# Maximum pass of two attention layers on three 32-row tiles of TensorE, three pieces at a time

## Chip, cores and metric

The kernel runs on one core of a Trainium2 chip. The metric is the device time of one execution in microseconds (us). The kernel before takes 1723.74 us (median of three runs, 1720.43 to 1726.5).

## What is computed

Four blocks follow each other on 2048 rows of 128 features: a Mamba block, an attention with a mixture of 16 experts behind it, a second attention, and a mixture of 8 experts with a shared one. The change touches the two attentions alone. Each is causal, with 16 heads of 8 features:

```python
scores = jnp.einsum('bhqd,bhkd->bhqk', q, k)
causal = jnp.tril(jnp.ones((s, s), bool))
scores = jnp.where(causal, scores, neg)
attn = jax.nn.softmax(scores, axis=-1)
ctx = jnp.einsum('bhqk,bhkd->bhqd', attn, v)
```

The inputs are float32. The softmax needs, for each query row, a number close to the largest score, which is subtracted before the exponential.

## The kernel before, in words

Attention works head by head. Queries and keys are each split into three 16-bit parts (`s.parts`), stored to DRAM (`q_parts`, `k_parts`), and loaded back as 72 rows, 9 products of a part of q with a part of k, 8 features each. There are two such copies per head: `s.mq`/`s.mk` for the maximum pass (query rows on the partitions of the result), and `s.eq`/`s.ek` for the scores (key rows on the partitions, with three more rows that hold the negated row maximum, so K is 75).

The maximum pass has 34 pieces per head (`MAX_PIECES`), 40 matmuls in all (L1126). A piece fills one bank of `psum_b`, which is a ring of NB = 4 banks. VectorE reads each piece in turn: 512 unmasked columns by a reduction (L1406), a block on the diagonal by a masked one (L1403). After the last piece of a head five small VectorE operations split the negated maximum (L1459 to L1463), TensorE turns it (L1130, the piece called `maxrow`), VectorE copies it (L1465), and SyncE sends it through DRAM into `s.eq`.

The score pass of a head has 36 pieces (L1138, on the diagonal with a mask matmul, L1141), each in one of LOOK = 3 banks of `psum_a`; ScalarE takes the exponential (L1315). The context (L1157) has 10 sets per head, each of 8 or 12 float32 matmul instructions of 32 output rows that go to four column tiles; ScalarE reads a chunk when it is complete (L1306). Every second head also has a `sum` (L1167) and a `turn` (L1174), which pass through the ring too.

`step_order` writes out TensorE's order for one head in 36 slots. A slot holds one score piece three ahead, then the ring pieces that are due, then the context set of that slot. VectorE's time per piece spreads the pieces: the pieces 17 to 33 of the next head in the first half of the step, `maxrow`, and the pieces 0 to 16 of the head after it (written with a prime below, as 0') in the second half. So one or two pieces stand between two score pieces nearly everywhere, each matmul in program order. `ring_wait(at)` waits until VectorE has read all pieces up to at - 4.

Ahead of the loop the prologue computes q, k and v by chunks of 512 columns, spreads the parts of head 0 with selector matmuls (L1038, 8 rows deep) into `s.mq`/`s.mk`, and runs the first pieces of head 0 early (L1053). `FIRST_RING` follows: the rest of head 0 and 17 pieces of head 1, before any score.

Of the 16 heads of a layer, the steps of heads 0 to 13 carry 34 pieces each, that of head 14 carries 17, that of head 15 none.

Of the kernel before, what the change touches and what calls it, by code (L numbers as in the profile page):

```python
# [12 lines left out]
P = 128  # L13
# [14 lines left out]
ROWS = 9 * HD  # L28
E0, F0, CAP = 16, 512, 2 * (T // 16)
# [8 lines left out]
def program(nc, a, out):  # L38

    with ExitStack() as ctx:  # L40
# [33 lines left out]
        spread_rows = sb("spread_rows", [HD, 2, 3, 9 * HD], BF16)  # L74
# [152 lines left out]
        def constants_pool(e):  # L227
# [31 lines left out]
            blocks = spread_rows[:, :, :, :].rearrange("p w i (r j d) -> p w i r j d", r=3, d=HD)  # L259
            for w in range(2):  # L260
                for i in range(3):
                    e.tensor_copy(blocks[:, 0, i, i, :, :] if w == 0 else blocks[:, 1, i, :, i, :],
                                  ident_bf[0:HD, 0:HD].unsqueeze(1).to_broadcast([HD, 3, HD])).then_inc(consts_ready, 1)
        SPREADS = 19
# [374 lines left out]
        def step_order(first=False, turns=False, maxima=True, early=True, scores=True):  # L639
# [7 lines left out]
            order = []  # L647
# [5 lines left out]
            total = sum(vector_time(x) for x in queue)  # L653
            done = 0
            for t in range(NSC):
# [13 lines left out]
            return order + queue  # L669

        def ring_of(order):
            return [x for x in order if x[0] in ("max", "maxrow", "sum", "turn")]
# [82 lines left out]
        def attention(L, x_in, norm, w_cols, wt_raw):  # L755
# [27 lines left out]
            s.q_dram = nc.dram_tensor(f"q_parts{L}", [NH, 3, HD, T], BF16).ap()  # L783
# [147 lines left out]

        def att_sync(e, s):
            for c in range(NC):
                cols = slice(c * CW, (c + 1) * CW)
                e.wait_ge(s.qk_split, c + 1)
                for i in range(3):
                    e.dma_start(s.q_dram[:, i, :, cols], s.parts[:, 0, i, cols]).then_inc(s.parts_stored, 16)
                for i in range(5):
                    e.dma_start(s.k_dram[:, i, :, cols], s.parts[:, 1, i % 3, cols]).then_inc(s.parts_stored, 16)
            e.wait_ge(s.parts_stored, 8 * NC * 16)  # L940
            e.wait_ge(s.pool_set, 1)

            def load(q, k, h, b, done):
                for r in range(3):
                    e.dma_start(q[24 * r:24 * r + 24, b, :],
                                s.q_dram[bass.ds(h, 1), :, :, :].rearrange("a i d t -> (a i d) t")).then_inc(done, 16)
                    e.dma_start(k[24 * r:24 * r + 24, b, :],
                                s.k_dram[bass.ds(h, 1), r:r + 3, :, :].rearrange("a i d t -> (a i d) t")).then_inc(done, 16)
# [7 lines left out]
            def step(h, b, load_max=True):  # L956

                e.wait_ge(s.context_done, NS_H * (h + 1))
                load(s.eq, s.ek, h + 1, 1 - b, s.e_loaded[1 - b])
                maxrow(h + 1, 1 - b)  # L960
                if load_max:
                    load(s.mq, s.mk, h + 3, 1 - b, s.m_loaded[1 - b])

            load(s.mq, s.mk, 1, 1, s.m_loaded[1])
            e.wait_ge(rows_made, 2 * NC * (s.L + 1))
            load(s.eq, s.ek, 0, 0, s.e_loaded[0])
            maxrow(0, 0)
            load(s.mq, s.mk, 2, 0, s.m_loaded[0])
# [3 lines left out]
            for h in range(NH - 4, NH - 1):  # L972
                step(h, h % 2, load_max=h + 3 < NH)
# [52 lines left out]
        def att_pe(e, s):  # L1026
# [6 lines left out]
            def spread(out_rows, w, c):  # L1033
# [3 lines left out]
                for i in range(3):  # L1037
                    m = e.matmul(out_rows, spread_rows[0:HD, w, i, :], s.parts[0:HD, w, i, c * CW:(c + 1) * CW], start=(i == 0), stop=(i == 2))  # L1038
                return m

            def early_piece(x):
# [6 lines left out]
                if kind == "rows":  # L1048
                    spread(early_bank(at)[0:ROWS, :], k, c).then_inc(early_filled, 1)
                else:  # L1050
                    e.wait_ge(rows_made, s.L * 2 * NC + 2 * (c + 1))
                    for i, c, width, place in MAX_PIECES[k][0]:
                        m = e.matmul(early_bank(at)[:, place:place + width], s.mq[0:ROWS, 0, i * P:(i + 1) * P],  # L1053
                                     s.mk[0:ROWS, 0, c * CW:c * CW + width], start=True, stop=True)
# [1069 lines left out]
```

## Time and profile before

| | |
|---|---|
| time, median of three runs | 1723.74 us |
| span of the profiled execution | 1721.0 us |
| busy: TensorE matmul / VectorE / ScalarE / GpSimd | 1485.9 / 1259.4 / 939.4 / 440.4 us |
| mean granted TensorE clock | 0.917 |
| score loop of the first attention | about 409 to 836 us |
| score loop of the second attention | about 1068 to 1494 us |

The profile is one execution. Its own device time isn't given beside the span; the median lies 2.7 us above the span, and the three runs lie 6 us apart. "Busy" for TensorE is a modelled value, since its matmuls overlap. A group of rows names line, engine, operation, result and operand, and the idle time of the engine just before it with the engine that ended it.

### The profile page before, as it was taken

The numbers are of one execution on the slowest core, as the hardware profiler recorded it, in microseconds if no ns is written. First come the engines' busy times: TensorE is split into PE (matmuls) and PEld (weight loads), VectorE is DVE, ScalarE is ACT, GpSimd is POOL, SyncE is SP. The second block draws the span as 40 slices with busy tenths as digits, with TensorE's granted clock in tenths as the row PEclk, the third lists the DMA queues.
The fourth block names the chain that finished last, engine by engine and source line by source line (L and its number), as shares of the span: only waits on it lengthen the run. The fifth ranks groups of instructions, "written<-read, shape, count | busy, mean of one in ns | idle before, by whom it ended". The sixth has DMA issues, their size and how long they took to land.

```text
span 1721.0 us, 29297 instructions
## 1 busy us (share of the span) xinstructions
PE 1485.9 (86%) x8521; PEld 686.7 (40%) x8522; DVE 1259.4 (73%) x2865; ACT 939.4 (55%) x1851; POOL 440.4 (26%) x304
## 2 busy tenths in 40 slices
PE   6757566789999999999639568999999999889998
PEld 3222122332334443443338432434434433356665
DVE  7699999678888888885282258888888888044444
ACT  3743323253777777777613251877777777641221
POOL 6479979321101011010135450000110101100000
PEclk9888999976999999999859865999999999979999
DMA  3112212041211112110073243111121111000001
GB/s 79 40 49 84 75 62 87 0 121 34 57 44 42 46 38 56 42 42 15 32 218 63 52 100 82 37 50 43 42 56 42 42 42 29 1 19 19 19 18 34
DMA packets 64436, 88.42 MB, mean 51 GB/s; under 512 B 13656, under 2 KB 47648, under 8 KB 64224
## 3 DMA queue, kind: packets, MB, share of 16 engines
q1 hardware_dynamic: 62320, 83.37, 17.1%
q0 software_dynamic: 2048, 4.20, 1.8%
q8 instruction: 35, 0.57, 0.1%
q14 instruction: 33, 0.27, 0.1%
HBM read 74.36 MB, written 13.17 MB: 51 GB/s over the span
## 4 chain that ended last, share of the span: by engine, by line
PE 70%; DVE 19%; ACT 6%; POOL 2%; issue 2%; DMA 1%; DVEq 0%; SPq 0%; POOLq 0%; ACTq 0%
PE psum_a L1157 17%; PE psum_a L1138 16%; PE psum_b L1126 13%; DVE arena L589 6%; DVE arena L556 4%; PE psum_a L1920 4%; PE psum_b L1920 4%; PE psum_b L1929 2%; ACT psum_a L480 2%; POOL arena L1672 2%; PE psum_a L1929 2%; PE psum_a L1141 2%; DVE extra L1406 2%; PE psum_a L309 2%; ACT arena L1315 1%
## 5 line engine op out<-in xcount | busy, mean ns | idle before, releaser
L1315 ACT ACTIVATE arena<-psum_a 128x512 f32<-128x512 f32 (+3 forms) x1280 | 594.2, 538 | 139.0 <-PE psum_a L1138 72.8
L1406 DVE TENSOR_REDUCE extra<-psum_b 128x1 f32<-128x512 f32 x768 | 487.5, 683 | 56.3 <-PE psum_b L1126 51.3
L1138 PE MATMUL psum_a<-arena 75*128 75x512 bf16 (+3 forms) x1280 | 418.0, 354 | 3.3 <-ACT arena L1315 2.1
L1126 PE MATMUL psum_b<-arena 72*128 72x512 bf16 (+2 forms) x1234 | 400.4, 362 | 3.3 <-DVE extra L1406 2.3
L1157 PE MATMUL psum_a<-arena,extra 128*32 128x512 f32 (+5 forms) x2944 | 313.4, 509 | 1.8 <-ACT arena L1315 1.4
L1403 DVE CUSTOM_DVE_ANT_0 extra<-psum_b,mask_q 128x128 bf16<-128x128 f32 (+3 forms) x512 | 225.0, 486 | 44.6 <-PE psum_b L1126 28.8
L1138 PEld LDWEIGHTS psum_a<-arena 75*128 75x128 bf16 x1280 | 119.3, 98 | 281.5 <-ACT arena L1315 206.6
L1002 POOL TENSOR_TENSOR arena<-arena 128x512 f32<-128x512 f32 x64 | 81.4, 1272 | 400.3 <-ACT arena L1306 269.5
L294 POOL TENSOR_TENSOR arena<-arena,extra 128x1024 f32<-128x1024 f32 x48 | 170.7, 3570 | 41.4 <-DVE arena L589 29.2
L1126 PEld LDWEIGHTS psum_b<-arena 72*128 72x128 bf16 x1234 | 114.5, 99 | 105.0 <-DVE extra L1406 13.9
L1157 PEld LDWEIGHTS psum_a<-arena,extra 128*32 128x32 f32 x2944 | 82.3, 108 | 120.1 <-ACT arena L1315 52.2
L1306 ACT ACTIVATE arena<-psum_a 128x512 f32<-128x512 f32 x128 | 76.4, 597 | 94.6 <-PE psum_a L1157 94.6
L987 POOL COPY extra<-arena 128x128 f32 (+1 forms) x32 | 9.5, 301 | 414.3 <-PE psum_a L1157 414.3
L394 PE MATMUL psum_b<-arena,ident 128*128 128x512 f32 x192 | 100.6, 662 | 16.3 <-DVE arena L566 10.9
L1141 PE MATMUL psum_a<-mask_k,ident_bf 128*128 128x128 bf16 x512 | 100.7, 223 | 0.0
L480 ACT ACTIVATE psum_a<-arena,a_neg 128x1024 f32<-128x1024 f32 x32 | 35.8, 1118 | 108.6 <-DVE arena L589 108.6
L384 PE MATMUL psum_a<-arena,select 96*128 96x512 bf16 x64 | 20.3, 399 | 69.8 <-DVE arena L556 68.8
L556 DVE TENSOR_TENSOR arena<-arena,psum_a 128x2048 f32<-128x2048 f32 x32 | 72.4, 2262 | 1.8 <-PE psum_a L384 1.8
L1920 PE MATMUL psum_a<-arena 128*128 128x512 f32 x144 | 67.2, 611 | 0.0
L394 PEld LDWEIGHTS psum_b<-arena,ident 128*128 128x128 f32 x192 | 39.8, 212 | 63.0 <-issue 45.0
L1920 PE MATMUL psum_b<-arena 128*128 128x512 f32 x144 | 64.8, 593 | 0.0
L1141 PEld LDWEIGHTS psum_a<-mask_k,ident_bf 128*128 128x128 bf16 x512 | 51.0, 100 | 31.9 <-issue 1.6
(321 smaller groups left out, 1734.2 us busy)
## 6 DMA issues: line engine op xcount, KB each, us to landing
arena<-q_parts SPq DMA_DIRECT2D x186, 96.0 KB
arena<-k_parts SPq DMA_DIRECT2D x186, 96.0 KB
extra<-c_rows SPq DMA_DIRECT2D x32, 512.0 KB, 3.6
arena<-in_L_ffn_fc_w_dram SPq DMA_DIRECT2D x32, 256.0 KB, 5.4
k_parts<-arena SPq DMA_DIRECT2D x40, 128.0 KB, 2.4
q_parts<-arena SPq DMA_DIRECT2D x24, 128.0 KB, 2.4
arena<-in_L_ffn_w_dram SPq DMA_DIRECT2D x24, 128.0 KB, 2.2
expert_outputs<-arena SPq DMA_DIRECT2D x16, 128.0 KB, 1.8
```

The source lines that it names most:

```text
L294: e.tensor_tensor(hc[step % 2][m], hs[step % 2][:, m, :], c_rows[step % NCB], ALU.mult).then_inc((hc0_done, hc1_done)[m], 1)
L394: i = e.matmul(psum_b[:, m * HALF + c * CW:m * HALF + (c + 1) * CW], ident[:, :], hc[step % 2][m][:, c * CW:(c + 1) * CW], start=(step % N ...
L556: e.tensor_tensor(dBu[step % 2], du[:, :, h * HALF:(h + 1) * HALF], psum_a[:, 0:HALF].unsqueeze(1).to_broadcast([P, NM, HALF]), ALU.mult). ...
L589: e.tensor_tensor_scan(hs[step % 2][:, m, :], (dA0, dA1[step % 2])[m], dBu[step % 2][:, m, :], start, ALU.mult, ALU.add).then_inc(scan_don ...
L1126: m = e.matmul(ps[:, at:at + width], s.mq[0:ROWS, b, i * P:(i + 1) * P], s.mk[0:ROWS, b, c * CW:c * CW + width], start=True, stop=True)
L1138: m = e.matmul(score_bank(p)[:, at:at + width], s.ek[0:ROWS + 3, b, j * P:(j + 1) * P], s.eq[0:ROWS + 3, b, (c + 1) * CW - width:(c + 1) * ...
L1141: m = e.matmul(score_bank(p)[:, at:at + P], ident_bf[:, :], mask_k[:, :], start=False, stop=True)
L1157: m = e.matmul(context_bank[32 * g:32 * g + 32, left:right], s.vs[:, b, j, :], probabilities(s, b, kind, quad, k, CW)[:, left:right], star ...
L1315: m = e.activation(probabilities(s, b, kind, quad, k, width), score_bank(p)[:, at:at + width], ACT.Exp)
L1403: m = e.tensor_tensor_reduce(unread[:, at:at + length], ps[:, at:at + length], mask_q[:, 2 * CW - length:], 1.0, NEG, ALU.add, ALU.max, s. ...
L1406: m = e.tensor_reduce(s.mpart[:, i, c:c + 1], ps[:, at:at + length], AX.X, ALU.max)
L1920: i = e.matmul(ps[:, (KH * m + k) * CW:(KH * m + k + 1) * CW], w[:, b, k * P:(k + 1) * P], xfT[:, c * CW:(c + 1) * CW], start=True, stop=True)
```

## The change

The maximum pass uses only parts 0 and 1 of q and k: four products, 32 rows (TILE_ROWS). These 32 rows are stored three times (COPIES) at partitions 0, 32 and 64 of `s.mq` and `s.mk`, so `MAX_ROWS` is 96. Three successive pieces form a group, called "burst" in the order; the first piece takes copy 0, the second copy 1, the third copy 2, each in its own bank of the ring. One wait stands ahead of a burst, for all three banks. The planner places a burst behind a context set when it is due by the count of VectorE's time, and elsewhere only when it would fit in whole. The prologue and `FIRST_RING` use copy 0 alone, one piece at a time. The scores keep their 75 rows.

```diff
+COPIES, TILE_ROWS = 3, 4 * HD
+MAX_ROWS = COPIES * TILE_ROWS
...
+            groups = []
+            for x in queue:
+                if x[0] == "max" and groups and groups[-1][0][0] == "max" and len(groups[-1]) < COPIES:
+                    groups[-1].append(x)
+                else:
+                    groups.append([x])
...
+            slots = NSC if early else 3 * NSC // 5
+            order, done = [], 0
             for t in range(NSC):
                 p = t + LOOK
                 if p < NSC or scores:
                     order.append(("scores", p % NSC, p // NSC))
-                while queue and done < total * (t + 1) / (NSC if early else 3 * NSC // 5):
-                    done += vector_time(queue[0])
-                    order.append(queue.pop(0))
...
+                behind_context = t in SET_SLOT
+                due = total * (t + 1) / slots
+                while groups and (done < due if behind_context else done + group_time(groups[0]) < due or groups[0][0][0] == "maxrow"):
+                    group = groups.pop(0)
+                    done += group_time(group)
+                    order += [group[0]] if group[0][0] != "max" else [("burst", [(n, ahead) for _, n, ahead in group], 0)]
...
+        Q_ORDER = (2, 0, 1, 0)
+        MAX_LOADS = 4 * COPIES * 16
...
-                for i in range(3):
-                    e.dma_start(s.q_dram[:, i, :, cols], s.parts[:, 0, i, cols]).then_inc(s.parts_stored, 16)
+                for i, part in enumerate(Q_ORDER):
+                    e.dma_start(s.q_dram[:, i, :, cols], s.parts[:, 0, part, cols]).then_inc(s.parts_stored, 16)
...
+            def load_max(h, b):
+                for r in range(COPIES):
+                    for j in range(2):
+                        rows = slice(TILE_ROWS * r + 2 * HD * j, TILE_ROWS * r + 2 * HD * (j + 1))
+                        e.dma_start(s.mq[rows, b, :],
+                                    s.q_dram[bass.ds(h, 1), 1 + j:3 + j, :, :].rearrange("a i d t -> (a i d) t")).then_inc(s.m_loaded[b], 16)
+                        e.dma_start(s.mk[rows, b, :],
+                                    s.k_dram[bass.ds(h, 1), 3 * j:3 * j + 2, :, :].rearrange("a i d t -> (a i d) t")).then_inc(s.m_loaded[b], 16)
...
-                for i in range(3):
-                    m = e.matmul(out_rows, spread_rows[0:HD, w, i, :], s.parts[0:HD, w, i, c * CW:(c + 1) * CW], start=(i == 0), stop=(i == 2))
+                for i in range(2):
+                    m = e.matmul(out_rows, spread_rows[0:HD, w, i, :], s.parts[0:HD, w, i, c * CW:(c + 1) * CW], start=(i == 0), stop=(i == 1))
...
+            def max_piece_of(b, n, k, copy):
+
+                rows = slice(TILE_ROWS * copy, TILE_ROWS * (copy + 1))
+                for i, c, width, at in MAX_PIECES[k][0]:
+                    m = e.matmul(ring(n)[:, at:at + width], s.mq[rows, b, i * P:(i + 1) * P], s.mk[rows, b, c * CW:c * CW + width],
+                                 start=True, stop=True)
                 m.then_inc(s.ring_filled, 1)
...
+                    elif what == "burst":
+                        if (0, 2) in k:
+                            e.wait_ge(s.m_loaded[b], MAX_LOADS * (pair + 1 + b))
+                        ring_wait(first_piece(kind, pair, b) + idx + len(k) - 1)
+                        for copy, (n, after) in enumerate(k):
+                            max_piece_of((b + after) % 2, phase(kind, b) + idx + copy, n, copy)
+                        idx += len(k)
```

Worked out from `step_order`, TensorE's order for one full head is, with S for score pieces, C for context sets, B for bursts and, in every second head, SUM and TURN:

```
S3 S4 S5 C0 B(17,18,19) B(20,21,22)
S6 S7 S8 C1 S9 S10 S11 [SUM] B(23,24,25) S12 C2 B(26,27,28)
S13 S14 S15 C3 B(29,30,31) S16 S17 [TURN] S18 S19 C4 B(32,33,0')
S20 S21 S22 S23 C5 B(1') MAXROW B(2',3',4')
S24 S25 S26 C6 S27 S28 S29 S30 C7 B(5',6',7') B(8',9',10')
S31 S32 S33 S34 C8 B(11',12',13') S35 S0 S1 S2 C9 B(14',15',16')
```

The memsets and copies that make `spread_rows` on GpSimd become 12 small copies in place of 6. A load of the maximum rows is 12 DMAs in place of 6.

## Rows read from the trace of the kernel before

**Rows 1.** The page's chain of work that ended last, shares by line.

```profile
PE psum_a L1157 17%; PE psum_a L1138 16%; PE psum_b L1126 13%; DVE arena L589 6%; DVE arena L556 4%; PE psum_a L1920 4%; PE psum_b L1920 4%; PE psum_b L1929 2%; ACT psum_a L480 2%; POOL arena L1672 2%; PE psum_a L1929 2%; PE psum_a L1141 2%; DVE extra L1406 2%; PE psum_a L309 2%; ACT arena L1315 1%
```

**Rows 2.** A window in the score loop: busy time per engine, clock, DMA.

```profile
688.00:731.00 43.00, 43.00 (x314) 17.15 (x307) 37.90 (x111) 33.49 (x71) 4.11 (x4) 1.00 0.16 42
```

**Rows 3.** Chain from 590 to 650 us, by line, and one piece.

```profile
by line: PE psum_a L1157 33.7%; PE psum_a L1138 33.0%; PE psum_b L1126 28.4%; PE psum_a L1141 3.1%; PE psum_b L1167 1.7%; PE psum_b L1174 0.7%; PE psum_b L1130 0.3%
...
600.47 0.32 PE psum_a L1138
```

**Rows 4.** ScalarE's timeline (start, length, what, idle): last context reads.

```profile
440.14 0.60 ACT L1306 ACTIVATE arena<-psum_a 128x512 f32<-128x512 f32 x1 [0.69 <-PE psum_a L1157]
...
786.83 0.60 ACT L1306 ACTIVATE arena<-psum_a 128x512 f32<-128x512 f32 x1 [0.69 <-PE psum_a L1157]
...
814.93 0.60 ACT L1306 ACTIVATE arena<-psum_a 128x512 f32<-128x512 f32 x1 [0.26 <-PE psum_a L1157]
...
836.01 0.60 ACT L1306 ACTIVATE arena<-psum_a 128x512 f32<-128x512 f32 x1 [1.19 <-PE psum_a L1157]
```

**Rows 5.** TensorE's timeline: context on column tiles, and full float32 matmuls (L1920).

```profile
599.40 1.07 PE L1157 MATMUL psum_a<-arena,extra 128*32 128x512 f32 x8
600.40 0.39 PE L1138 MATMUL psum_a<-arena 75*128 75x512 bf16 x1
...
1599.44 3.60 PE L1920 MATMUL psum_a<-arena 128*128 128x512 f32 x8
```

**Rows 6.** VectorE's timeline: reads of 512, the split, two masked pieces, maxrow.

```profile
607.48 3.27 DVE L1406 TENSOR_REDUCE extra<-psum_b 128x1 f32<-128x512 f32 x5
...
612.88 0.22 DVE L1459 TENSOR_REDUCE extra<-extra 128x16 f32<-128x64 f32 x1
...
614.02 0.42 DVE L1403 CUSTOM_DVE_ANT_0 extra<-psum_b,mask_q 128x256 bf16<-128x256 f32 x1
...
615.40 0.21 DVE L1465 COPY extra<-psum_b 48x128 bf16<-48x128 bf16 x1
```

**Rows 7.** Timeline at 605 us: a ring matmul and the read that waited.

```profile
605.26 0.38 PE L1126 MATMUL psum_b<-arena 72*128 72x512 bf16 x1
...
605.68 0.69 DVE L1406 TENSOR_REDUCE extra<-psum_b 128x1 f32<-128x512 f32 x1 [0.20 <-PE psum_b L1126]
```

**Rows 8.** ScalarE's timeline: eight exponentials on end.

```profile
603.78 3.88 ACT L1315 ACTIVATE arena<-psum_a 128x512 f32<-128x512 f32 x8
```

**Rows 9.** TensorE's timeline, first layer: its wait for the split and what follows.

```profile
803.41 0.26 PE L1130 MATMUL psum_b<-ident_bf,extra 128*128 128x128 bf16 x1 [1.31 <-DVE extra L1463]
...
806.86 0.75 PE L1157 MATMUL psum_a<-arena,extra 128*32 128x320 f32 x12
```

**Rows 10.** The same in the second layer.

```profile
1462.40 0.22 PE L1130 MATMUL psum_b<-ident_bf,extra 128*128 128x128 bf16 x1 [1.31 <-DVE extra L1463]
...
1464.42 0.75 PE L1157 MATMUL psum_a<-arena,extra 128*32 128x320 f32 x12
```

**Rows 11.** Windows of 1 us at these two places.

```profile
804.00:805.00 1.00, 1.00 (x8) 0.00 (x0) 0.00 (x0) 0.00 (x0) 0.00 (x0) 0.50 0.12 28
...
1463.00:1464.00 1.00, 1.00 (x11) 0.21 (x3) 0.00 (x0) 0.32 (x1) 0.00 (x0) 1.00 0.06 12
```

**Rows 12.** SyncE's timeline: first and last of six loads of the maximum rows.

```profile
617.45 0.31 SPq L945 DMA_DIRECT2D arena<-q_parts  x1
...
619.74 0.30 SPq L947 DMA_DIRECT2D arena<-k_parts  x1
```

**Rows 13.** Timeline of the prologue: three spreading matmuls, then VectorE waiting.

```profile
379.33 1.49 PE L1038 MATMUL psum_b<-arena,spread_rows 8*72 8x512 bf16 x3
...
381.55 0.29 DVE L1403 CUSTOM_DVE_ANT_0 extra<-psum_b,mask_q 128x128 bf16<-128x128 f32 x1 [1.42 <-PE psum_b L1053]
```

**Rows 14.** GpSimd's timeline: copies that make the selectors, next wait.

```profile
22.13 1.28 POOL L262 COPY spread_rows<-ident_bf 8x24 bf16<-8x24 bf16 x6
...
36.27 0.60 POOL L273 CAST arena<-arena 32x512 bf16<-32x512 f32 x1 [11.98 <-ACT arena L416]
```

More of the change, by code:

```diff
@@ L652, in step_order, with group_time @@
                 queue.insert(min(found + 2, len(queue)), ("maxrow", 0, 1))
-            total = sum(vector_time(x) for x in queue)
-            done = 0
+            groups = []
+            for x in queue:
+                if x[0] == "max" and groups and groups[-1][0][0] == "max" and len(groups[-1]) < COPIES:
+                    groups[-1].append(x)
+                else:
+                    groups.append([x])
+            def group_time(group):
+                return sum(vector_time(x) for x in group)
+            total = sum(group_time(group) for group in groups)
+            slots = NSC if early else 3 * NSC // 5
+            order, done = [], 0
             for t in range(NSC):
@@ L668, in step_order @@
                         order.append(("context", n, 0))
-            return order + queue
-        def ring_of(order):
-            return [x for x in order if x[0] in ("max", "maxrow", "sum", "turn")]
+                behind_context = t in SET_SLOT
[4 more added lines that the diff above has]
+                    order += [group[0]] if group[0][0] != "max" else [("burst", [(n, ahead) for _, n, ahead in group], 0)]
+            assert not groups
+            return order
+        def ring_of(order):
+            ring = []
+            for what, k, ahead in order:
+                if what == "burst":
+                    ring += [("max", n, after) for n, after in k]
+                elif what in ("maxrow", "sum", "turn"):
+                    ring.append((what, k, ahead))
+            return ring
         PAIRS = NH // 2
@@ L1052, in early_piece @@
                     for i, c, width, place in MAX_PIECES[k][0]:
-                        m = e.matmul(early_bank(at)[:, place:place + width], s.mq[0:ROWS, 0, i * P:(i + 1) * P],
-                                     s.mk[0:ROWS, 0, c * CW:c * CW + width], start=True, stop=True)
+                        m = e.matmul(early_bank(at)[:, place:place + width], s.mq[0:TILE_ROWS, 0, i * P:(i + 1) * P],
+                                     s.mk[0:TILE_ROWS, 0, c * CW:c * CW + width], start=True, stop=True)
                     m.then_inc(early_filled, 1)
@@ L1189, in step @@
                         context(h, b, k)
-                    else:
-                        if what == "max" and ahead == 2 and k == 0:
-                            e.wait_ge(s.m_loaded[b], 96 * (pair + 1 + b))
+                    elif what == "burst":
[5 more added lines that the diff above has]
+                        idx += len(k)
+                    else:
                         ring_wait(first_piece(kind, pair, b) + idx)
```

75 lines of the change are left out of this document (37 added, 38 removed).

## Prediction

> **What bounds the kernel now.** I read the page's chain first. The maximum pass's matmuls (L1126) are 13% of the whole time on it, beside 17% for the context and 16% for the scores [rows 1]: 1721.0 x 0.13 = 224 us of TensorE work, nearly all in the two score loops. The windows inside a loop show TensorE busy all of the time at full clock, VectorE 37.90 of 43 us (88%) and ScalarE 33.49 (78%) [rows 2]. The chain from 590 to 650 us is TensorE alone [rows 3]. So TensorE sets the loop, with VectorE 12% behind it.
>
> A head takes (786.83 - 440.14) / 13 = 26.67 us; the last head, with no maximum pass, takes 836.01 - 814.93 = 21.1 us and is ScalarE's [rows 4]. Of the 26.67 us the maximum matmuls hold 28.4%, 7.6 us [rows 3]; all other TensorE work is 19.1 us. VectorE needs 0.88 x 26.67 = 23.5 us. So even maximum matmuls that cost nothing could bring a head to some 23.5 to 24 us and no lower.
>
> **What the change removes and adds on TensorE.** It removes the 40 separate matmuls, 7.6 us a head, and adds 12 bursts, 11 with three pieces and one with a single piece. The trace of before has no row tiles. The nearest row is the context, where four column tiles run side by side: 8 instructions in 600.40 - 599.40 = 1.00 us, while 8 of the same length on the full array take 3.60 us [rows 5]. One instruction streams for 0.43 us (3.60 / 8 = 0.45 less its share of the tail), so two rounds of four tiles are 0.86 us, and the tiles cost 0.14 us beyond their streams. A burst is one stream of 0.22 us and that 0.14: 0.36 us. Behind the burst the first full-array matmul holds the chain 0.32 us in place of 0.22 [rows 3]; behind a context that 0.10 is paid today too, so it is new only for the three bursts that stand elsewhere or split a full-mode stretch. Bursts: 12 x 0.36 + 3 x 0.10 = 4.6 us. Bounds for one burst: 0.25 (little beyond one stream) and 0.50 (a changeover of 0.14 more); I take 0.36, from the context, the one row with tiles side by side.
>
> The Trainium skill (TensorEngine Tiling, Key Properties) says that a change of the tiling mode drains TensorE, which agrees with the 0.10 us above. The same skill (TensorE: Matmul & The Clock Gate, Measured speedup vs the span model) gives 3.07 times for four row tiles of 512 columns; by an estimate from that page a burst of three would cost about 0.28 us, and the sum below would fall by 12 x 0.08 x 28 = 27 us. No run so far shows it.
>
> **Where the order makes TensorE wait.** The ring has four banks and a burst takes three, so the burst behind another needs the first two pieces of that other to be read. Between two bursts with work in between this costs nothing: the score pieces and the context take about 2 us, as long as three reads of 3.27 / 5 = 0.65 us [rows 6]. But the written order has three places where the next burst follows with too little between.
> - C0, B(17,18,19), B(20,21,22): the first read starts 0.42 us after the matmul [rows 7], two reads take 1.27 us, a semaphore about 0.1; less the burst's own 0.36, TensorE waits 1.43 us.
> - C7, B(5'..7'), B(8'..10'): the same with a masked read, 1.5 us.
> - B(32,33,0'), ..., B(1'), MAXROW, B(2'..4'): piece 1' must be read, and VectorE first reads 32 and 33 (1.27), splits (614.02 - 612.88 = 1.14) and reads 0' and 1' (615.40 - 614.02 = 1.38) [rows 6]. With the fill and a semaphore that is 4.3 us from the start of the burst; TensorE's own work meanwhile (S20 to S23, C5, B(1'), MAXROW) is 3.1 us: it waits 1.2 us.
>
> Together 4.1 us a head, where it now waits nowhere. In program order the score pieces stand behind each of these waits. ScalarE has three pieces and a context read in hand, about 2.1 us at 3.88 / 8 = 0.49 us a piece [rows 8], while context, two bursts and the wait take some 3.1 us. So it runs dry for about 1 us three times a head, and after that TensorE meets it. A score piece may start when the exponential three pieces earlier is done. Set down in program order with 0.22 us a piece and 0.49 us an exponential, one head has these waits: S12 0.4, S19 0.05, S23 0.1, S29 and S30 0.4, S34 0.2, S2 0.15; 1.3 us in all (bounds 0 and 2.5). Between C5 and C8 no burst is placed for two contexts, so VectorE runs dry there too, for about 1.8 us: its spare 12% is spent.
>
> **The sum.** One full head: 19.1 + 4.6 + 4.1 + 1.3 = 29.1 us, 2.4 us more than now. There are 14 such heads in each layer: 28 x 2.4 = +67 us. Head 14 has bursts singly except one pair ahead of MAXROW; its wait for the split grows from 1.31 us [rows 9, 10] to about 3, of which ScalarE's slack hides most: +0.5 us a layer. Head 15 and `FIRST_RING` (VectorE's own pace) are as before.
>
> **The clock.** The trace has two equal waits of 1.31 us of TensorE, one in each layer [rows 9, 10]. After the first the granted clock was 0.50 (1.2 GHz), after the second 1.00 (2.4 GHz) [rows 11]; from the end of the wait to the same context 3.45 us passed against 2.02. So a wait of this size costs 1.43 us more in one case of two. The change makes 84 of them. At one in two, with a third of the loss lying where TensorE would meet ScalarE anyway, that is 84 x 0.5 = +42 us; bounds 0 and 84 x 1.43 = 120.
>
> **Small parts.** Spreading takes two matmuls for three: at some 0.43 us each (1.49 for three, with the tail), two of them ahead of the VectorE that waits 1.42 us for TensorE [rows 13]: -1 us a layer. The row copies on ScalarE have the same columns, so the same time. Loads: 6 more DMAs at (619.74 - 617.45) / 5 = 0.46 us, 2.8 us of SyncE's queue per head [rows 12]. Queued behind them is the score load of the next head, which waits for a context that ends 6 us after the last of them today; the maximum rows are wanted a head later. In the prologue the 12 loads end near 386 us where head 1's pieces come near 398. One more store per chunk (about 0.65 us) lies beside VectorE's work. Nothing for all of these, and up to 3 us a layer if SyncE ran late. Six more selector copies at 1.28 / 6 us fit into the 11.98 us for which GpSimd waits next [rows 14].
>
> All: 1723.7 + 67 + 1 + 42 - 2 = 1832 us; I say 1832. The profiled span is 1721.0, so the sum on it would be 1829.
>
> **Rivals.**
> - *The waits are covered (faster).* Place: the three pairs. If bursts cost 0.25 and VectorE reads a little sooner (waits 3.6 in all) and ScalarE never runs dry, a head is 19.1 + 12 x 0.25 + 0.3 + 3.6 = 26.0, and 28 x -0.7 = -20 us: 1704 us. It decides as soon as bursts, waits and ScalarE's gaps sum to less than the 7.6 us removed; mine sum to 10.0. For it: VectorE has 12% to spare, and the planner spreads bursts by its time. Against it: four banks can't hold two bursts, and a matmul stream alone is 0.22 us.
> - *Row tiles don't run side by side (more slowly still).* Three streams, 0.66 + 0.14 = 0.80 us a burst; on 10 of 12 bursts this isn't hidden in a wait: +4.4 us a head, +123 us: 1955 us. For it: no row shows row tiles. Against it: column tiles do run together [rows 5].
> - *Every wait drops the clock.* 120 in place of 42: 1910 us. For it: one case of two did. Against it: the other did not.
> - *It balances.* Waits 3.0, bursts 4.3: 26.7 us a head, about 1724 plus or minus 5.
>
> **How the numbers follow.** Forecast 0.63, covered waits 0.10, balance 0.05, clock always 0.12, no concurrency 0.10. The forecast's own range is 1765 (no clock loss, bursts 0.30) to 1895. The range leaves out most of the covered case and of the serial one: 1735 to 1940. A measurement here can tell about 0.3% (5 us) from no change. Faster by more 0.10, within 0.05, slower by more 0.85.
>
> **What would show it.** In the profile after: maximum matmuls in threes with starts a few hundredths apart (right) or 0.2 us apart (the serial rival); TensorE idle 1.2 to 1.5 us three times a head until VectorE's L1406 or L1403; ScalarE's and VectorE's waits for TensorE grown; heads near 29 us; the granted clock in the loop below 1.00. The forecast is wrong if VectorE is busy over 95% of a head, or if TensorE's waits for VectorE sum to less than 3 us a head.

## The result and the profile after

The changed kernel takes 1895.76 us (median of four runs, 1889.52 to 1905.11) against 1722.09 us before: a ratio of 1.1013, 95% interval 1.0978 to 1.1048. It is 10% slower. The forecast was 1832 us with a range of 1735 to 1940, slower with a chance of 0.85. The side and the range held; of the 174 us that were lost, the forecast had 110 (1832 - 1722).

The page of the changed kernel: the granted clock in 40 slices, the chain, and the groups of the loop (L1361 is L1315 of before, L1452 and L1449 are L1406 and L1403, L1162 is L1126, L1195 and L1176 are the context and the scores):

```profile
PEclk9888899858898898888859766989979988969999
...
PE 57%; DVE 25%; ACT 9%; issue 5%; POOL 2%; DMA 1%; DVEq 0%; SPq 0%; ACTq 0%; POOLq 0%
PE psum_a L1195 15%; PE psum_a L1176 13%; PE psum_b L1162 7%; DVE extra L1452 6%; DVE arena L595 5%; ACT arena L1361 5%; DVE arena L562 4%; PE psum_a L1966 3%; PE psum_b L1966 3%; DVE extra L1449 3%; PE psum_b L1975 2%; ACT psum_a L486 2%; POOL arena L1718 2%; PE psum_a L1975 2%; PE psum_a L1179 1%
...
L1361 ACT ACTIVATE arena<-psum_a 128x512 f32<-128x512 f32 (+3 forms) x1280 | 578.6, 543 | 346.6 <-PE psum_a L1176 277.1
L1449 DVE CUSTOM_DVE_ANT_0 extra<-psum_b,mask_q 128x128 bf16<-128x128 f32 (+3 forms) x512 | 225.5, 487 | 148.5 <-PE psum_b L1162 143.3
L1162 PE MATMUL psum_b<-arena 32*128 32x512 bf16 (+3 forms) x1234 | 184.5, 392 | 119.7 <-DVE extra L1452 89.2
```

Beside [rows 1]: the maximum matmuls fell from 13% of the chain to 7%, which is 224 us to 133 us. But TensorE's share as a whole fell from 70% to 57%, VectorE's unmasked reads went from 2% to 6%, and every engine waits more. ScalarE's idle time ahead of the exponentials went from 139.0 to 346.6 us, 277.1 of it until a score matmul; VectorE's ahead of its masked reads from 44.6 to 148.5 us. The busy times of VectorE and ScalarE are as before. Nothing of their work grew; they wait.

ScalarE's timeline, the last context read of heads 0 and 13 in the first layer, to be set beside [rows 4]:

```profile
446.80 0.60 ACT L1352 ACTIVATE arena<-psum_a 128x512 f32<-128x512 f32 x1 [1.24 <-PE psum_a L1195]
...
873.30 0.60 ACT L1352 ACTIVATE arena<-psum_a 128x512 f32<-128x512 f32 x1 [1.34 <-PE psum_a L1195]
```

(873.30 - 446.80) / 13 = 32.8 us a head, where it was 26.67. In the second layer it is 32.5. Two whole heads from the windows view, beside [rows 2]: an even one (with `sum` and `turn`) and an odd one.

```profile
677.49:707.95 30.46, 25.30 (x204) 8.58 (x201) 24.04 (x66) 20.37 (x44) 1.53 (x2) 1.00 0.16 46
1448.62:1483.02 34.40, 29.59 (x192) 8.87 (x189) 23.01 (x62) 20.57 (x45) 4.09 (x4) 0.80 0.15 41
```

The even head ran at full clock and took 30.46 us, 2.9 more than the 27.54 us of its like before. The odd one, which has less to do, ran at a mean clock of 0.80 and took 34.40 us. An odd head before took 25.92 us. So two losses lie on each other: one that is there at full clock, and one that the clock adds.

Where the first comes from, in the timeline of the first of these heads, from C0 to the piece S6:

```profile
678.47 1.06 PE L1195 MATMUL psum_a<-arena,extra 128*32 128x512 f32 x8
...
679.46 0.39 PE L1162 MATMUL psum_b<-arena 32*128 32x512 bf16 x3
...
679.89 1.88 DVE L1452 TENSOR_REDUCE extra<-psum_b 128x1 f32<-128x512 f32 x3 [0.33 <-PE psum_b L1162]
...
681.23 0.39 PE L1162 MATMUL psum_b<-arena 32*128 32x128 bf16 x4 [1.38 <-DVE extra L1452]
...
681.56 0.82 PE L1176 MATMUL psum_a<-arena 75*128 75x512 bf16 x3
...
682.06 1.57 ACT L1361 ACTIVATE arena<-psum_a 128x512 f32<-128x512 f32 x3 [1.78 <-PE psum_a L1176]
```

The other two long waits of the same head, at MAXROW and at C7, and a score matmul that waits for ScalarE:

```profile
696.02 0.40 PE L1162 MATMUL psum_b<-arena 32*128 32x128 bf16 x5 [1.06 <-DVE extra L1449]
...
702.22 0.40 PE L1162 MATMUL psum_b<-arena 32*128 32x512 bf16 x4 [1.54 <-DVE extra L1452]
...
703.63 0.39 PE L1176 MATMUL psum_a<-arena 75*128 75x512 bf16 x1 [0.26 <-ACT arena L1361]
```

The three matmuls on three row tiles take 0.39 us together, as long as one of them alone, and the next full matmul follows a burst by 681.56 - 681.23 = 0.33 us: a burst is cheap, as forecast. Between the two bursts TensorE stands still for 1.38 us until VectorE has read two pieces. The same head has waits of 1.06 us at MAXROW, 1.54 us at C7, and a short one of 0.30 us at B(26,27,28). ScalarE, with no new score, stands for 1.78 us behind the wait at C0 (start 682.06), 1.64 us behind that at MAXROW and 2.59 us behind that at C7.

The second comes right behind such waits. Windows of 1 us in the odd head; the columns are the busy times of TensorE, its loads, VectorE, ScalarE, GpSimd, then the granted clock:

```profile
1451.00:1452.00 1.00, 0.01 (x2) 0.00 (x0) 0.96 (x2) 0.35 (x1) 0.47 (x1) 1.00 0.74 193
1452.00:1453.00 1.00, 0.62 (x6) 0.28 (x7) 0.96 (x3) 0.00 (x0) 0.79 (x1) 1.00 0.46 102
1453.00:1454.00 1.00, 1.00 (x12) 0.51 (x12) 1.00 (x5) 0.86 (x2) 0.00 (x0) 0.71 0.00 0
...
1459.00:1460.00 1.00, 1.00 (x8) 0.23 (x5) 0.12 (x1) 0.60 (x1) 0.00 (x0) 0.50 0.00 0
1460.00:1461.00 1.00, 1.00 (x9) 0.40 (x11) 1.00 (x2) 0.51 (x2) 0.95 (x1) 0.88 0.00 0
```

TensorE is idle from 1451 to 1452.4, and from 1453.4 on the clock stands at 0.50 (1.2 GHz) for some 7 us; behind the one wait of [rows 9, 11] it was some 3 us. All three waits of this head were followed by such a stretch, of 7, 3 and 3 us, and none of those in the even head at full clock. How many there are shows over heads 1 to 13 of both layers:

```profile
446.80:873.30 426.50, 364.41 (x2532) 115.03 (x2529) 304.38 (x830) 265.70 (x573) 37.80 (x40) 0.87 0.15 41
1189.84:1612.76 422.92, 359.63 (x2532) 113.64 (x2529) 304.95 (x830) 265.83 (x573) 37.81 (x40) 0.88 0.15 42
```

These 26 heads hold 78 waits of 0.97 us or more for VectorE. The clock stands at 0.50 in 30 stretches, 208 us in all. Each begins within 2 us after the end of one of these waits, and they last from 3.4 to 17 us.

### The profile page after: what moved, and what is told of

The parts are those of the page before. It is cut to its first block, busy times and chain, and to the rows that moved or that the text cites. A ratio compares the mean times of both kernels' runs of the same rounds, so it can differ in the third digit from the quotient of the medians.

```text
span 1892.5 us, 29100 instructions
## 1 busy us (share of the span) xinstructions
PE 1520.7 (80%) x8506; PEld 633.3 (33%) x8506; DVE 1260.0 (67%) x2865; ACT 935.5 (49%) x1851; POOL 443.6 (23%) x310
## 4 chain that ended last, share of the span: by engine, by line
PE 57%; DVE 25%; ACT 9%; issue 5%; POOL 2%; DMA 1%; DVEq 0%; SPq 0%; ACTq 0%; POOLq 0%
PE psum_a L1195 15%; PE psum_a L1176 13%; PE psum_b L1162 7%; DVE extra L1452 6%; DVE arena L595 5%; ACT arena L1361 5%; DVE arena L562 4%; PE psum_a L1966 3%; PE psum_b L1966 3%; DVE extra L1449 3%; PE psum_b L1975 2%; ACT psum_a L486 2%; POOL arena L1718 2%; PE psum_a L1975 2%; PE psum_a L1179 1%
## 5 line engine op out<-in xcount | busy, mean ns | idle before, releaser
L1361 ACT ACTIVATE arena<-psum_a 128x512 f32<-128x512 f32 (+3 forms) x1280 | 578.6, 543 | 346.6 <-PE psum_a L1176 277.1
L1452 DVE TENSOR_REDUCE extra<-psum_b 128x1 f32<-128x512 f32 x768 | 480.8, 682 | 107.3 <-PE psum_b L1162 104.9
L1176 PE MATMUL psum_a<-arena 75*128 75x512 bf16 (+3 forms) x1280 | 392.5, 392 | 23.0 <-ACT arena L1361 17.8
L1195 PE MATMUL psum_a<-arena,extra 128*32 128x512 f32 (+5 forms) x2944 | 362.0, 579 | 1.7 <-ACT arena L1361 1.4
L1449 DVE CUSTOM_DVE_ANT_0 extra<-psum_b,mask_q 128x128 bf16<-128x128 f32 (+3 forms) x512 | 225.5, 487 | 148.5 <-PE psum_b L1162 143.3
L1162 PE MATMUL psum_b<-arena 32*128 32x512 bf16 (+3 forms) x1234 | 184.5, 392 | 119.7 <-DVE extra L1452 89.2
L1176 PEld LDWEIGHTS psum_a<-arena 75*128 75x128 bf16 x1280 | 112.0, 102 | 244.7 <-ACT arena L1361 138.6
L1162 PEld LDWEIGHTS psum_b<-arena 32*128 32x128 bf16 x1234 | 43.7, 93 | 402.6 <-DVE extra L1452 208.7
L1195 PEld LDWEIGHTS psum_a<-arena,extra 128*32 128x32 f32 x2944 | 86.3, 114 | 99.5 <-issue 55.6
L1179 PE MATMUL psum_a<-mask_k,ident_bf 128*128 128x128 bf16 x512 | 110.0, 243 | 0.0
L1517 DVE COPY arena<-psum_b 128x512 f32<-128x512 f32 x16 | 11.0, 690 | 90.9 <-PE psum_b L1205 90.9
L1179 PEld LDWEIGHTS psum_a<-mask_k,ident_bf 128*128 128x128 bf16 x512 | 56.8, 111 | 12.4 <-issue 7.5
```

Source lines behind the costliest of these rows:

```text
L1162: m = e.matmul(ring(n)[:, at:at + width], s.mq[rows, b, i * P:(i + 1) * P], s.mk[rows, b, c * CW:c * CW + width], start=True, stop=True)
L1176: m = e.matmul(score_bank(p)[:, at:at + width], s.ek[0:ROWS + 3, b, j * P:(j + 1) * P], s.eq[0:ROWS + 3, b, (c + 1) * CW - width:(c + 1) * ...
L1179: m = e.matmul(score_bank(p)[:, at:at + P], ident_bf[:, :], mask_k[:, :], start=False, stop=True)
L1195: m = e.matmul(context_bank[32 * g:32 * g + 32, left:right], s.vs[:, b, j, :], probabilities(s, b, kind, quad, k, CW)[:, left:right], star ...
L1361: m = e.activation(probabilities(s, b, kind, quad, k, width), score_bank(p)[:, at:at + width], ACT.Exp)
L1449: m = e.tensor_tensor_reduce(unread[:, at:at + length], ps[:, at:at + length], mask_q[:, 2 * CW - length:], 1.0, NEG, ALU.add, ALU.max, s. ...
```

## Experiments

**e1: the bursts placed evenly.** One line of the planner:

```diff
-                while groups and (done < due if behind_context else done + group_time(groups[0]) < due or groups[0][0][0] == "maxrow"):
+                while groups and done < due:
```

> Same bursts of three row tiles, but each is placed in the slot in which VectorE's count makes it due, so no two bursts stand side by side. Theory (the loss is the waits at the three adjacent places, and the clock that these waits lose): TensorE's waits for VectorE fall from about 4 us a head to under 1, the granted clock in the loops returns to 1.00, a head takes 19.1 + 12 x 0.33 + about 1.0 for the changeovers + 1 of waits = 25.1 us, some 1.5 us less than the kernel before: about 1680 us (1665 to 1710). Rival (row tiles themselves are the loss, by their changeovers or because they keep the clock low): heads stay above 30 us at a clock near 0.86, 1870 us or more.

Measured: 1686.16 us, a ratio to the kernel before of 0.9792 (0.9754 to 0.983). Two windows inside its loops, the chain of the first, and TensorE's waits for VectorE in the even head from 667 to 694 us:

```profile
600.00:640.00 40.00, 38.05 (x303) 12.44 (x297) 36.74 (x108) 31.58 (x67) 3.11 (x4) 1.00 0.21 55
1300.00:1340.00 40.00, 37.28 (x301) 12.57 (x299) 36.85 (x96) 30.71 (x67) 3.10 (x4) 1.00 0.26 65
...
by line: PE psum_a L1195 27.8%; PE psum_a L1176 26.1%; PE psum_b L1162 14.2%; DVE extra L1452 11.6%; issue 8.3%; DVE extra L1449 4.3%; PE psum_a L1179 2.2%; PE psum_b L1212 1.1%; DVE extra L1522 0.9%; DVEq L1499 0.7%; DVE extra L1505 0.6%;
...
673.60 0.39 PE L1162 MATMUL psum_b<-arena 32*128 32x512 bf16 x3 [0.38 <-DVE extra L1452]
...
683.15 0.40 PE L1162 MATMUL psum_b<-arena 32*128 32x128 bf16 x5 [0.33 <-DVE extra L1449]
...
689.19 0.39 PE L1162 MATMUL psum_b<-arena 32*128 32x512 bf16 x3 [0.62 <-DVE extra L1452]
```

The clock is 1.00 in both loops. The three listed are all the waits for VectorE of that head, 0.38 + 0.33 + 0.62 = 1.3 us in place of 4.3. (An odd head has two, 0.78 and 0.62 us.) Heads take 25.0 and 26.5 us, 0.9 and 1.0 us less than before. VectorE is busy for 36.74 of 40 us and TensorE for 38.05, and VectorE's reads are now 16% of the chain beside TensorE's 71%: the loop is close to both, and a head is still 1.7 us above the floor of 24 us that the prediction named. The rival falls: row tiles in bursts of three cost neither the time nor the clock. With the same bursts, the same loads and the same 32 rows, only the places differ between 1686 and 1896 us. This is the fastest version of all.

**e6: only two of the three pairs taken apart.**

```diff
             assert not groups
+            for at in range(len(order) - 3):
+                if order[at][0] == "burst" and order[at + 1][0] == "burst" and order[at + 2][0] == order[at + 3][0] == "scores":
+                    order[at + 1:at + 4] = order[at + 2:at + 4] + [order[at + 1]]
             return order
```

> The changed kernel; only the second burst of the pairs at C0 and at C7 is moved behind the next two score pieces. The pair around MAXROW stays. Theory: two of the three waits (1.38 and 1.54 us, with the exponentials that ScalarE misses behind them) shrink to a third or less, so a head at full clock falls by 2 to 2.5 us, and two thirds of the clock's loss (about 90 us in all) goes: 1895 - 60 - 60 = 1775 us (1750 to 1800). Rival (adjacency is harmless, bursts behind contexts or the burst's length are the loss): above 1860 us.

Measured: 1794.1 us (two runs, 1781.6 and 1806.6; ratio 1.043, 1.026 to 1.060). Three heads of the longer run in the windows view, and the waits for the two moved bursts in the first of them:

```profile
744.66:772.26 27.60, 23.94 (x192) 7.95 (x189) 22.80 (x62) 20.59 (x45) 4.09 (x4) 1.00 0.18 51
772.26:801.23 28.97, 25.17 (x204) 8.54 (x201) 24.06 (x66) 20.69 (x45) 1.53 (x2) 1.00 0.18 48
801.23:832.16 30.93, 27.82 (x192) 8.20 (x189) 22.89 (x62) 20.71 (x44) 4.09 (x4) 0.83 0.08 20
...
748.42 0.40 PE L1165 MATMUL psum_b<-arena 32*128 32x128 bf16 x4 [0.84 <-DVE extra L1455]
...
767.38 0.39 PE L1165 MATMUL psum_b<-arena 32*128 32x512 bf16 x4 [1.00 <-DVE extra L1455]
```

The two heads at full clock take 27.60 and 28.97 us, 1.4 and 1.5 us less than with the pairs. I had expected 2 to 2.5, with the two waits down to a third or less; they are 0.84 and 1.00 us, so a moved burst still waits for more than half of the time. The third, an odd one too, ran at a lower clock behind the MAXROW wait that remains, and took 3.3 us longer than its like. Moving two bursts by two places wins back 100 of 174 us: the places are the cause. What is left of the loss has three waits a head, the two shortened ones and the full one at MAXROW.

**e5: the order without the tiles.** The kernel before, 72 rows on the full array, with the change's planner and its wait for three banks, and with this branch in TensorE's step:

```diff
+                    elif what == "burst":
...
+                        ring_wait(first_piece(kind, pair, b) + idx + len(k) - 1)
+                        for copy, (n, after) in enumerate(k):
+                            ring_piece(h + after, (b + after) % 2, phase(kind, b) + idx + copy, ("max", n))
+                        idx += len(k)
```

> The kernel before (72 rows on the full array) with only the planner and the burst wait of the change: the same order, three matmuls of 72 rows one behind the other. It parts the order from the tiles. Theory (the order's adjacent places make TensorE wait, and these waits lose the clock, whatever the matmuls are): a head is 26.7 us of work, plus waits of about 1.2, 1.2 and 1.0 us (each shorter by the longer burst) and 1 us at ScalarE, so 30.8 us at full clock, and the clock falls below 1.00 in the loops; 1722 + 28 x 4.1 + some 40 to 90 for the clock: 1880 to 1930 us. Rival (the waits matter little, the row tiles lose the clock): clock 1.00 in the loops and at most 1850 us.

Measured: 1954.63 and 1992.69 us, so no sharp number. The trace is that of the longer run, whose mean clock was 0.855; the shorter one had 0.876, and the kernel before 0.915. TensorE's timeline with the waits of one even head, and windows around them:

```profile
780.12 0.82 PE L1146 MATMUL psum_b<-arena 72*128 72x128 bf16 x4 [0.95 <-DVE extra L1431]
...
795.98 0.83 PE L1146 MATMUL psum_b<-arena 72*128 72x128 bf16 x5 [0.97 <-DVE extra L1428]
...
802.51 0.82 PE L1146 MATMUL psum_b<-arena 72*128 72x512 bf16 x4 [1.12 <-DVE extra L1431]
...
790.00:800.00 10.00, 8.65 (x63) 3.29 (x65) 7.42 (x31) 6.91 (x16) 0.00 (x0) 1.00 0.09 26
800.00:810.00 10.00, 8.63 (x43) 2.59 (x38) 5.68 (x14) 4.15 (x9) 0.00 (x0) 0.71 0.14 35
810.00:820.00 10.00, 9.47 (x42) 2.59 (x41) 4.62 (x11) 3.59 (x10) 1.55 (x2) 0.60 0.22 59
```

The waits are there at the same three places, 0.95 us at C0, 0.97 at MAXROW and 1.12 at C7, near the expected 1.0 to 1.2. The clock is lost too: 1.00 in the stretch before 800, 0.71 and 0.60 in the two behind the third wait. The mean clock of both runs is below that of the kernel before. So the order alone, on the full array, does both kinds of harm. The time was 25 to 63 us above the upper end of what I had said; heads come to 71.66 us a pair in this trace. The clock stands at 0.50 for 223 of the 931 us of its heads 1 to 13 in both layers, and that can cost at most half of it, so a head at full clock would be at least (931 - 112) / 26 = 31.5 us where I had said 30.8. That term was low; how much of the rest is the clock isn't measured, as no head ran at full clock.

**e7: TensorE kept at work in the waits.** The order and the tiles of the change; five useless full-array matmuls where TensorE would wait, into a bank that it owns:

```diff
+                FILLERS = 5
+                steps = ORDERS[kind][b]
+                for place, (what, k, ahead) in enumerate(steps):
+                    fill = what == "burst" and place + 1 < len(steps) and steps[place + 1][0] == "burst"
...
                         for copy, (n, after) in enumerate(k):
+                            if fill and copy == len(k) - 1:
+                                for _ in range(FILLERS):
+                                    e.matmul(ring(phase(kind, b) + idx + copy), s.mq[0:MAX_ROWS, (b + after) % 2, 0:P],
+                                             s.mk[0:MAX_ROWS, (b + after) % 2, 0:CW], start=True, stop=True)
                             max_piece_of((b + after) % 2, phase(kind, b) + idx + copy, n, copy)
...
+                            if place + 1 < len(steps) and steps[place + 1][0] == "burst":
+                                for _ in range(FILLERS):
+                                    e.matmul(ring(phase(kind, b) + idx), s.mq[0:MAX_ROWS, (b + ahead) % 2, 0:P],
+                                             s.mk[0:MAX_ROWS, (b + ahead) % 2, 0:CW], start=True, stop=True)
                             maxrow_piece(h + ahead, phase(kind, b) + idx)
```

> The changed kernel with five useless full-array matmuls (96 rows, 512 columns, 0.22 us each) before the last piece of the first burst of each pair, and before MAXROW where a burst follows it; they write a bank that the following matmul overwrites. VectorE has two pieces to read meanwhile, so nothing waits for them. Theory (idle time of TensorE in the waits loses the clock): the waits of 1.38 to 1.54 us shrink to 0.3 us, the granted clock returns to 1.00, heads take about 29 and 30.5 us, and the time falls by the clock's share alone: about 1805 us (1790 to 1830). Rival (the clock is low for another reason, the tiles' light work): 1895 us or more, clock near 0.86.

Measured: 1806.54 us (two runs, 1806.09 and 1807.0; ratio 1.0502, 1.0472 to 1.0533), against an expected 1805. An odd and an even head:

```profile
618.78:647.81 29.03, 27.97 (x207) 9.47 (x204) 22.98 (x62) 20.28 (x45) 4.09 (x4) 1.00 0.18 48
647.81:678.28 30.47, 29.25 (x219) 9.97 (x216) 24.24 (x66) 20.37 (x44) 1.53 (x2) 1.00 0.17 46
```

Full clock, 29.03 and 30.47 us, and every one of the heads 1 to 13 of both layers within 0.15 us of these. 30.47 us is also what the changed kernel's own heads at full clock take (30.46), so the fillers hide wholly in the waits and change nothing but the clock. This parts the loss in two: 1806.5 - 1720.6 = 86 us (1720.6 is the kernel before, run beside e7) are the waits and what follows them at full clock, and 1895.8 - 1806.5 = 89 us are the clock. More work on TensorE makes the kernel 89 us faster. The rival, tiles as light work, falls for the bursts of three.

**e2: three pieces on one tile.**

```diff
-                            max_piece_of((b + after) % 2, phase(kind, b) + idx + copy, n, copy)
+                            max_piece_of((b + after) % 2, phase(kind, b) + idx + copy, n, 0)
```

> The changed kernel with its order and waits, but all three pieces of a burst use copy 0, so they stand on one row tile. Theory (three row tiles run side by side and a burst costs about one stream): a burst grows from 0.33 to about 0.76 us, on 10 of 12 bursts outside the waits, +3 to +4 us a head, about 1980 us (1960 to 2010). Rival (row tiles don't overlap here): no change, 1895 us.

Measured: 2300.41 us in one run, far beyond both. A burst at full clock, the full matmul behind it, and heads 1 to 13 of the first layer:

```profile
704.12 0.82 PE L1162 MATMUL psum_b<-arena 32*128 32x512 bf16 x3
...
704.87 0.39 PE L1176 MATMUL psum_a<-arena 75*128 75x512 bf16 x1
...
460.90:1069.77 608.87, 577.96 (x2530) 161.81 (x2529) 308.94 (x830) 270.80 (x572) 37.67 (x40) 0.61 0.11 29
```

The burst holds TensorE for 704.87 - 704.12 = 0.75 us where three tiles take 0.33: that part of the theory holds, and row tiles do run side by side. With the clock of the changed kernel that would be some 1980 us, as expected. The further 320 us go with a lower clock: its mean is 0.707 over the execution against 0.856, and 0.61 and 0.62 over heads 1 to 13 of the two layers against 0.87 and 0.88. No run sizes the two apart. The waits can't explain that clock by their length: the order is the same and the waits are shorter than in the changed kernel, 0.53 to 0.95 us, yet whole heads stand at 0.50.

**e3: one piece at a time on one tile.**

```diff
-                if x[0] == "max" and groups and groups[-1][0][0] == "max" and len(groups[-1]) < COPIES:
+                if x[0] == "max" and groups and groups[-1][0][0] == "max" and len(groups[-1]) < 1:
...
+                while groups and done < due:
```

> The maximum pass on 32 rows, one piece at a time on copy 0, each in the slot in which it is due, nearly the order of the kernel before. It measures the changeover between tile and full array by itself. Theory (0.10 us for a changeover, TensorE bound, clock 1.00): some 30 separated pieces a head at 0.10 us more each, +3 us a head, about 1806 us (1790 to 1840). Rival (a changeover costs nothing of its own, the 0.10 us belongs to the context's float32): about 1722 us. A third (0.2 us each way): 1900 us or more.

Measured: 2166.21 us in one run. TensorE alternating at full clock, and three windows:

```profile
704.98 0.39 PE L1162 MATMUL psum_b<-arena 32*128 32x512 bf16 x1
705.30 0.39 PE L1176 MATMUL psum_a<-arena 75*128 75x512 bf16 x1
705.62 0.39 PE L1162 MATMUL psum_b<-arena 32*128 32x128 bf16 x2
```

```profile
700.00:800.00 100.00, 100.00 (x609) 31.38 (x609) 76.00 (x202) 69.56 (x137) 8.39 (x9) 1.00 0.16 42
1190.50:1205.00 14.50, 14.50 (x56) 4.03 (x55) 7.75 (x17) 6.75 (x15) 0.00 (x0) 0.50 0.20 43
...
1236.22:1766.41 530.19, 530.19 (x1846) 118.18 (x1848) 242.29 (x601) 217.84 (x418) 27.96 (x30) 0.50 0.10 25
```

Each change between tile and full array costs 0.10 us, both ways: 0.32 us from start to start in place of 0.22. Heads at full clock take 31.49 and 32.89 us, 5.5 us over before, 0.17 us for each of the 33 pieces; I had counted one of the two ways. And the second loop starts at 1190.5 us at a clock of 0.50 and stays there until 1766, for some 575 us, with TensorE busy in all of it. In the first loop heads 3 to 13 ran at full clock.

**e9: full-array work added to e3**, one useless matmul ahead of each piece:

```diff
+                if fill:
+                    e.matmul(ring(n), s.mq[0:MAX_ROWS, b, 0:P], s.mk[0:MAX_ROWS, b, 0:CW], start=True, stop=True)
                 for i, c, width, at in MAX_PIECES[k][0]:
```

> e3 (pieces of 32 rows one at a time on one row tile) with one useless full-array matmul (96 rows, 512 columns) ahead of each piece, written to the same bank and overwritten. e3 ran some 530 us of the second loop at a granted clock of 0.50 with TensorE never idle. Theory A (single 32-row tiles are what the clock counts as light work): the added full-array work lifts the clock to 1.00 in both loops, a head is 31.5 + 34 x 0.22 = 39 us, and the time is about 1722 + 28 x 12.3 = 2070 us, less than e3 in spite of more work. Theory B (the many changes of tiling mode hold the clock down): the clock stays at 0.50 in long stretches and the time is 2400 us or more.

Measured: 2473.64 us in one run. Heads 1 to 13 of its two loops:

```profile
486.45:1297.23 810.78, 810.78 (x2972) 190.15 (x2971) 335.84 (x830) 298.66 (x572) 37.61 (x40) 0.60 0.08 22
...
1656.46:2188.43 531.97, 531.97 (x2972) 161.90 (x2971) 334.01 (x830) 296.55 (x573) 37.65 (x40) 1.00 0.12 33
```

In the first loop the clock was mostly 0.50 in spite of the added work, at a mean of 0.60; the same code ran at 1.00 through all 13 heads of the second. Theory A falls: full-array work between the pieces wasn't enough. Theory B has its number and its long stretches in the first loop, but not in the second. What is left fits it in part, but it also fits a clock that, once low, is simply kept low by such a mixture whatever the tiles are, and no run parts the two. It is one run of each, and the low loop is the second in e3 and the first in e9. Why the clock stays low there is open.

**e8: bursts of two in the even order of e1** (`len(groups[-1]) < 2`).

> The evenly placed order of e1 with bursts of two pieces on two row tiles in place of three. It prices a burst. Theory (a burst costs 0.33 us and some 0.10 for the change of mode, whether it holds two or three): 18 bursts for 12, +6 x 0.43 = 2.6 us of TensorE a head on one that has about 1.5 us idle: a head 1.1 to 2 us longer than in e1, about 1725 us (1705 to 1745). Rival (VectorE bounds e1, and smaller bursts feed it more evenly): 1686 us or less.

Measured: 1733.04 us over eight runs, which fall in two groups, 1715 to 1717 and 1733 to 1735 (ratio 1.0042, 1.0001 to 1.0082). A head:

```profile
600.17:625.89 25.72, 25.72 (x190) 8.39 (x189) 22.98 (x62) 20.99 (x44) 4.12 (x4) 1.00 0.19 55
```

The trace is one of the lower group. This odd head takes 25.72 us against 25.0 in e1, and TensorE is busy in all of it: e1's idle time is used up, and 0.7 us a head more. What parts the two groups isn't known. Both lie in the expected range and above e1: three to a burst is better than two.

**e10: a filler in the first ring of e1**, the same added matmul in `FIRST_RING` alone.

> e1 with one useless full-array matmul ahead of each piece of FIRST_RING, where the granted clock is 0.50 and VectorE sets the pace, so that the score loop starts at full clock. Theory (the clock at the loop's start is what the first ring's light work left): the clock rises before the first score instead of some 5 us after it; about 3 us less per layer, 1680 us (1674 to 1688). Rival (the added work makes TensorE the slower one in the first ring at 1.2 GHz, 0.43 + 0.43 us against VectorE's 0.65 us a piece, before the clock rises): 1690 us or more.

Measured: 1711.32 us, a ratio of 0.9942 (0.9925 to 0.9959): 25 us slower than e1. Windows ahead of and around its first score:

```profile
389.00:400.00 11.00, 11.00 (x23) 2.12 (x22) 7.51 (x18) 0.00 (x0) 1.88 (x1) 0.50 0.19 44
...
415.00:420.00 5.00, 5.00 (x12) 0.97 (x11) 3.19 (x10) 0.00 (x0) 0.00 (x0) 0.50 0.56 118
...
425.00:430.00 5.00, 5.00 (x38) 1.68 (x37) 3.48 (x10) 3.35 (x8) 0.00 (x0) 0.75 0.00 0
```

With TensorE busy without a gap from 389 us, the clock still stood at 0.50 until 427 us. At that clock the filler and the piece take 0.54 us each, 1.08 us together where VectorE needs 0.65 us a piece. So TensorE set the pace of the ring, and the loop of each layer began 14 us later than in e1. The rival is right.

Shorter reads on VectorE, the direct way to shorten the waits (half of the columns, so that the subtracted number is no longer the row's maximum), gave no result on the chip. That VectorE's time for the reads sets the length of the waits rests on the places of e1 and e6 and on the releasers in the trace.

## Why the prediction was right, and what it missed

**The bound and the side.** TensorE set the loop before, the maximum matmuls could give at most their 7.6 us, and the ring of four banks makes TensorE wait where bursts of three stand side by side. All of this is in the trace after, at the three places named. It is shown, not only argued: e6 moves two bursts and more than half of the loss goes, e1 places all evenly and all of it goes; e5 keeps the order without tiles and the loss stays.

**The burst.** Forecast 0.36 us and 0.10 us for the array's return; measured 0.33 us from burst to full matmul. From start to start the 12 bursts of the even head hold 4.0 us, where the forecast had 12 x 0.36 = 4.3. The estimate from the context's column tiles was good. The Trainium skill's figure for four row tiles (TensorE: Matmul & The Clock Gate, Measured speedup vs the span model), by which I had estimated 0.28 us, gives less than the trace's 0.33. The Trainium skill's statement that a change of the tiling mode drains TensorE (TensorEngine Tiling (Array Packing), Key Properties) agrees with the 0.10 us a change in e3.

**The waits.** Forecast 1.43, 1.5 and 1.2 us, measured 1.38, 1.54 and 1.06. A fourth, 0.30 us at B(26,27,28) in even heads alone, wasn't forecast.

**The sum at full clock.** Forecast +2.4 us a head, measured +3.0 (29.03 and 30.47 of e7 against 25.92 and 27.54). Over 28 heads that is 85 us for 67. The term that was too small is TensorE's wait for ScalarE, forecast at 1.3 us a head. I let ScalarE run dry for about 1 us three times, and it stood for 1.78, 1.64 and 2.59 us. Behind each it must catch up, and TensorE meets it there: from start to start, the score matmuls that waited for an exponential held TensorE 1.9 us longer than others of their width in the even head above, and 2.1 us in an odd head of e7.

**The clock: the step that failed in size.** Forecast 42 us (bounds 0 and 120), measured 89 by e7. Over heads 1 to 13 of both layers the changed kernel loses 156.0 us against before and e7 78.7, so 77.3 us fall on 78 waits, 1.0 us each, where the forecast had 0.5. The forecast's parts erred both ways. The chance of one in two was rather high: 30 low stretches for 78 waits. The price of one was far too low: 77.3 / 30 = 2.6 us, where I had taken 1.43 from the one stretch of some 3 us in [rows 9]. These stretches last 208 / 30 = 6.9 us on average, and the longest run on over the next wait. The third that I had struck off for what ScalarE would hide was a quarter: 208 us at half clock could cost at most 104, and cost 77.3. So the term failed by taking the length of a stretch from one case.

**The small parts.** Outside heads 1 to 13 the span grew by 171.5 - 156.0 = 15.5 us. Of these 10.1 us lie ahead of the end of the two heads 0: from the first score to the last context read a head 0 takes 39.8 and 35.9 us in place of 30.8 and 30.6, 14.3 us more, which the forecast has among its 28, and what stands ahead of the first score is 2.3 and 1.9 us shorter, where 1 us a layer was said; heads 14 and 15 together grew by 0.9 us in one layer and 2.8 us in the other, where 0.5 was said for each; 1.7 us are all the rest. The added DMAs, stores and selector copies show no wait of their own.

**The rivals.** Covered waits fell (TensorE idles as said), and so did the balance at 1724 us. No concurrency fell (e2 against the change). That every wait drops the clock fell by count, 30 stretches for 78 waits, yet by time it was the nearest: 1910 us. Both terms that missed, ScalarE's and the clock's, were too small, and within the clock's the chance taken too high hid a part of the price taken too low; that the total stayed within the range is in that part luck.

## What to carry to other kernels

Grouping work to use an engine better also groups its demand for buffers. With four banks and groups of three, a group needs the first two banks of the one before it, so the distance between groups has to cover the reader's time for two pieces. A planner that fills gaps behind fixed places breaks that: here it made the kernel 10% slower, where the same three-tile matmuls, evenly placed, make it 2% faster.

A wait of TensorE can have a second price, in the clock. Here three waits of about 1.0 to 1.5 us a head made it 3.0 us longer at full clock, and 3.0 more by the clock (77.3 / 26); the shorter waits of e1, at most 0.78 us, cost no clock. Test it by filling the wait with useless matmuls: if the time falls, it was the clock.

## What the runs showed of the hardware that I had not expected

- Useless matmuls in the waits made the kernel 89 us faster (e7), by the granted clock alone (heads 1 to 13 at 1.00 in place of 0.78 to 1.00).
- The clock can stand at 0.50 with TensorE never idle in the profile: 575 us of e3, 38 us of the first ring and the loop's start in e10. In both, matmuls on one 32-row tile alternate with full-array ones. The kernel before also starts its loops at 0.50, and leaves this state within some 9 us; e1, with its bursts of three, within 6. In e2, three matmuls on one tile in place of three tiles, in the same order and with shorter waits, took the mean clock of the loops from 0.87 to 0.61. The cause is open.
- A change between a row tile and the full array costs 0.10 us at full clock in each direction (e3: 0.32 against 0.22 us) and 0.11 us at half clock (e3: 0.54 against 0.43).
